# A recommender's attention kernel without a loop: one pair of first-layer banks, a base in PSUM, slots laid out in two halves

## The chip, the cores and the metric

One Trainium2 chip, of which the program uses one core. The metric is the device time in microseconds (us). A core has five engines with a queue each: PE (TensorE, matrix multiplies; PEld is its loading of weights), DVE (VectorE), ACT (ScalarE), POOL (GpSimd) and SP (SyncE, which here only issues transfers). They wait for one another through semaphores.

## The reference

For 512 rows, each with 200 earlier items and a 0/1 mask, `uid`, `mid`, `cat` and the items' own `mid` and `cat` are looked up in tables with 64 columns:

```python
u = user_table[uid]
cur = concat([mat_table[mid], cat_table[cat]], axis=1)                    # 512 x 128
hist = concat([mat_table[historical_mid], cat_table[historical_cat]], axis=2)   # 512 x 200 x 128
comb = concat([cur_e, hist, cur_e - hist, cur_e * hist], axis=2)          # cur_e: cur for every item
h = sigmoid(comb @ lau_w1 + lau_b1)            # 256 columns
h = sigmoid(h @ lau_w2 + lau_b2)               # 128 columns
aw = (h @ lau_w3 + lau_b3)[..., 0]
scores = softmax(where(mask == 1, aw, NEG)) * mask
lau = einsum('bt,bte->be', scores, hist)
hmean = sum over t of mask * hist / sum of mask
x = _bn(concat([u, cur, lau, hmean]))          # batch norm over the 512 rows
# then two layers with batch norm and leaky relu, 448 -> 512 -> 256, and one to 2 columns
```

## The kernel before

**Folding.** `comb @ lau_w1` of one row is a product of its items with a matrix that is this row's own: `w_base + w_prod * cur` (w_base is block 1 minus block 2 of lau_w1, w_prod block 3), and a bias per row. DVE makes this matrix, `w_row` (128x256), with one `scalar_tensor_tensor` per row (line 1162); its two inputs with 256 columns, `w_prod` and `w_base`, lie in SBUF.

**Tiling.** Only items whose mask is 1 are kept. The rows are ranked by their number of kept items, and 16 rows with ranks from different classes make a *unit*: 32 units, 13 tiles of 128 slots each. A unit has four *quarters* of four rows (one row in each group of 32 slots), so there are 128 quarters. The plan for ranked rows is `SORTED`; a second one, `GENERAL`, is for masks that don't fit and isn't executed with these inputs.

**Stages.** Work is laid out by hand as a pipeline over *ticks*, one per quarter, and `walk` (line 373) calls `tick` on every engine in the same order. In tick t PE does, in this order: the first layer of quarter t-2 (`ps_z1`, line 620: two halves m of the 256 columns, four rows each), the scores of t-4 (line 632), the transposes of the gathered tiles of t-1 (line 642), in every fourth tick the pooling of a unit (line 653), the second layer of t-3 (line 662), and last the one-hot products of quarter t (line 676), which look up categories by multiplication. ACT does the two Tanh (lines 847 and 867) and copies of transposes (line 858). DVE sums the one-hot products' parts (line 1116), makes the one-hot codes (line 1131), in some ticks the mask and softmax steps (lines 1147, 1154, 1123, 1125, 1138), and then `w_row` for t-1 (line 1162). POOL gathers table rows, 128 per instruction, 18 gathers per unit (line 477), into a ring of four units; SP brings the categories to all partitions (`cat_rows`, line 410).

**The loop.** The first `peel` units (8, so 32 ticks) are written out; the remaining 24 run in a loop of six passes with 16 ticks each, on each of PE, DVE, ACT and SP. POOL writes out 4 units and loops over the rest. Six ticks to drain the pipeline follow.

**First-layer banks.** PSUM has eight banks. `ps_z1` has four of them, two pairs; quarters alternate between the pairs, and PE waits at quarter q for ACT's Tanh of quarter q-2 (line 615).

**Slots.** Items must be laid out in slots before they can be gathered. The rows of the first 8 units are laid out before the pipeline starts. Those of units 8 and up are prepared by DVE during ticks 1 to 19, in pieces after its ticks (`prepare`, `start_group`, `shift_group`, `end_group`: lines 1036 to 1085, integer instructions with 600 elements). After tick 20 (`SPREAD`) PE lays both kinds (category and material) out with 96 products into a pair of `ps_z1` banks (line 596); after tick 21 (`TURN`) ACT copies the categories (line 912), DVE transposes both kinds (line 1101), and PE and ACT wait for these. ACT's `copy_idx` takes the indices for unit n at tick 4n-8, and POOL gathers by them. SP stores the later categories after its tick 31.

**The end.** After the last unit comes the network on `x` (lines 584, 800, 808), whose first layer uses all four `ps_z1` banks, and four scatters of the result (line 575).

Of the kernel before, what the change touches and what calls it, by code (L numbers as in the profile page):

```python
# [10 lines left out]
ALU = mybir.AluOpType  # L11
# [37 lines left out]
def firsts(widths):  # L49
    return [[(sum(widths[b][g] for b in range(a)), widths[a][g]) for g in range(G)] for a in range(4)]  # L50


SORTED = Plan(units=S, halves=1, tiles=(range(0, 4), range(4, 7), range(7, 10), range(10, 13)),
              by_product=(2, 2, 2, 2), windows=firsts(WIDTHS), peel=8, ring=4, pairs=2)
GENERAL = Plan(units=2 * S, halves=2, tiles=tuple(range(4 * a, 4 * a + 4) for a in range(4)),
# [36 lines left out]
def rec_kernel(nc, r_uid, r_mid, r_cat, r_historical_mid, r_historical_cat, r_mask, user_table,  # L92
# [10 lines left out]
    with ctx:  # L103
# [152 lines left out]

        ps_hist = bank("ps_hist")
        ps_z1 = [[bank(f"ps_z1_{k}_{m}") for m in range(M1)] for k in range(2)]
        ps_z2 = bank("ps_z2")
        ps_soft = bank("ps_soft")  # L260
# [48 lines left out]
        shared_done = sem("shared_done")  # L309
        setup_done = sem("setup_done")  # L310
        user_flipped = sem("user_flipped")
        user_ready = sem("user_ready")
# [46 lines left out]

        PACK, SPREAD, TURN = 19, 20, 21  # L360

# [11 lines left out]
        def walk(eng, plan, tick, then=None):  # L373
            quarters = 4 * plan.units
            peel = 4 * plan.peel
            for t in range(peel):
                tick(At(plan, 0, t))
                if then is not None:
                    then(t)
            with eng.Fori(peel // BODY, quarters // BODY) as i:  # L380
                for j in range(BODY):
                    tick(At(plan, i, j))
            for t in range(quarters, quarters + LAG):
                tick(At(plan, 0, t))
# [18 lines left out]
        def spread_loop(sp, plan):  # L403
# [20 lines left out]
            else:  # L424
# [6 lines left out]
                sp.wait_ge(cat_stored, 16 * G * 2)  # L431
            for t in range(4 * plan.peel):
                tick(At(plan, 0, t))
            if plan.halves == 1:
                store(1, SINCE[1], S)
            with sp.Fori(4 * plan.peel // BODY, 4 * plan.units // BODY) as i:
                for j in range(BODY):
                    tick(At(plan, i, j))
# [41 lines left out]
        def gather_loop(pool, plan):  # L480
# [15 lines left out]

            for n in range(BODY // 4):
                unit(0, n)
            with pool.Fori(1, 4 * plan.units // BODY) as i:
                for j in range(BODY // 4):  # L500
                    unit(i, j)
# [102 lines left out]
        def tensor_loop(pe, plan):  # L604
# [4 lines left out]
            def tick(t):  # L609
                z = t.ago(2)  # L610
                if z.within:

                    wait(pe, hist_taken, z.q + 1)
                    wait(pe, w_row_ready, z.q + 1)
                    wait(pe, t1_ready, M1 * (z.q - 1))
                    for m in range(M1):
                        at = 0
                        for g in range(G):
                            first, width = plan.windows[z.a][g]
                            last = pe.matmul(ps_z1[z.two][m][:, at:at + width], w_row[:, z.two, g, m * P:(m + 1) * P],  # L620
                                             hist_t[:, z.pair, g, first:first + width], start=True, stop=True)
                            at += width
                        last.then_inc(z1_done, 1)
# [58 lines left out]
                if isinstance(t.q, int) and t.q in early:  # L682
                    pe.wait_ge(x0_ready, 2)
                    pe.wait_ge(t1_ready, M1 * quarters)
                    pe.wait_ge(loaded_mlp, LOADED_MLP)
                    for m in early[t.q]:
                        mlp1(pe, m, range(0, 2))

            def then(t):
                if plan.halves == 1 and t == SPREAD:  # L690
                    pe.wait_ge(tok_ready, 2)
                    pe.wait_ge(t1_ready, M1 * (t - 1))
                    for kind in (1, 0):
                        spread(pe, ps_z1[t % 2][kind], kind, GROUPS[1], sorted_window)
                if plan.halves == 1 and t == TURN:
                    pe.wait_ge(slots_turned, 4)
                    pe.wait_ge(small_ready, 2)

            walk(pe, plan, tick, then)
# [119 lines left out]
        def scalar_loop(act, plan):  # L819
# [14 lines left out]
            def tick(t):  # L834
# [3 lines left out]
                if z.within:  # L838
                    wait(act, z2_done, z.q - 1)
                    for m in range(M1):  # L840
# [4 lines left out]
                        for g in range(G):  # L845
                            width = plan.windows[z.a][g][1]
                            last = act.activation(t1[:, z.two, m, at:at + width], ps_z1[z.two][m][:, at:at + width],  # L847
                                                  ACT.Tanh, scale=0.5,
                                                  bias=z1_bias[:, m, bass.ds(z.row(g), 1)])
                            at += width  # L850
# [58 lines left out]
            def then(t):  # L909
                if plan.halves == 1 and t == TURN:  # L910
                    act.wait_ge(slots_spread, 3)
                    act.activation(cat_small[:, 1, 0:per_unit * W], ps_z1[SPREAD % 2][1][:, 0:per_unit * W],
                                   ACT.Copy).then_inc(small_ready, 1)
                    act.wait_ge(slots_turned, 4)

# [117 lines left out]
        HALF_SHIFTS = [range(0)] * 3 + [range(half, half + 1) for half in range(2 * BITS)]  # L1033
        assert len(HALF_SHIFTS) == PACK < SPREAD < TURN < 4 * (SORTED.peel - SORTED.ring) + 8

# [58 lines left out]

        def turn_slots(dve, turn, banks, width):

            for kind in (1, 0):
                dve.wait_ge(slots_spread, 2 * turn + 2 - kind)
                if kind == 1:
                    dve.wait_ge(small_ready, turn + 1)  # L1100
                dve.transpose(turned[:, kind, turn, 0:width], banks[kind][:, 0:width]).then_inc(slots_turned, 1)

        def vector_loop(dve, plan):
# [5 lines left out]
            def tick(t):  # L1109
# [49 lines left out]
                if z.within:  # L1159
                    wait(dve, z1_done, M1 * (z.q - 1))  # L1160
                    for g in range(G):
                        last = dve.scalar_tensor_tensor(out=w_row[:, z.two, g, :], in0=w_prod,  # L1162
                                                        scalar=cur_t[:, bass.ds(z.row(g), 1)],
                                                        in1=w_base[:, :], op0=ALU.mult, op1=ALU.add)
                    last.then_inc(w_row_ready, 1)
# [16 lines left out]
            def then(t):  # L1182
# [13 lines left out]
                if t == PACK:  # L1196
                    end_group(dve, group_chain, 1)
                if t == TURN:
                    turn_slots(dve, 1, ps_z1[SPREAD % 2], width)

            if plan.halves == 2:
# [14 lines left out]
                for h in range(2):  # L1216
                    turn_slots(dve, h, ps_z1[h], width)
                dve.wait_ge(levels_ready, 2)
            else:
                turn_slots(dve, 0, ps_z1[0], width)  # L1220
            walk(dve, plan, tick, then)
# [147 lines left out]
```

## Time and profile before

| | us |
|---|---|
| median of 3 runs without the profiler (lowest, highest) | 887.33 (887.0, 887.76) |
| the profiled execution's own time | 892.57 |
| its span, from the first to the last instruction | 890.6 |
| PE busy (share of the span) | 815.2 (92%) |
| DVE busy | 632.7 (71%) |
| POOL busy | 610.8 (69%) |
| ACT busy | 445.0 (50%) |

The profiled execution took 892.57 us, of which the span's 890.6 us are instructions. Busy time is time in which an engine executes; register, branch and semaphore instructions don't count. A matmul's end is modelled, so that a busy PE isn't always a PE at its peak. Times in the rows below are us from the span's start. In a timeline, equal instructions that follow each other are one row with their count, and the bracket at the end tells how long the engine sat idle before the row and what released it; "issue" is an engine that waited for nothing that the profile shows. The name `ps_z` stands for the banks `ps_z1` and `ps_z2`, `t` for `t1`, `t2` or `x1`, and `w_raw` for the tensor in which `w_prod` lies.

### The profile page before, as it was taken

The page shows a single profiled execution, that of the slowest core. Times are in us where ns is not written, and L with a number is a line of the kernel's source. Part 1 is how long each engine was busy: PE and PEld are TensorE (multiplying, and loading weights), DVE is VectorE, ACT ScalarE, POOL GpSimd, SP SyncE. Part 2 cuts the span into 40 slices and gives each one's busy share as a digit, 9 for nine tenths or more (in the row PEclk, how much of TensorE's full clock was granted, in tenths as well). Part 3 has the DMA queues.
Part 4 walks back from the last instruction along what each step waited for, and adds up shares of the span by engine and source line. Part 5 has one row for each costly group of instructions (what it writes and reads, how often), then busy time and mean ns, then how long its engine had stood idle before and what let it go on. Part 6 is the DMA issues. An engine that isn't in the chain of part 4 may idle for free. (4 is left out here: it accounts for less than half of the span.)

```text
span 890.6 us, 22995 instructions
## 1 busy us (share of the span) xinstructions
PE 815.2 (92%) x7403; PEld 648.5 (73%) x7403; DVE 632.7 (71%) x2148; ACT 445.0 (50%) x1460; POOL 610.8 (69%) x662
## 2 busy tenths in 40 slices
PE   3788999999999998999899989999899989999871
PEld 2376777788888887888788878888688878888431
DVE  8488989857777775777577766777577757777251
ACT  4125545545555554555455545555455545555310
POOL 6387777777777777777777777777777777770001
PEclk9879999999999999999899999999899989999985
DMA  7232222233233333223333243333333423230000
GB/s 174 21 50 35 34 35 33 37 36 41 36 39 38 39 38 39 40 37 38 39 36 38 38 41 37 39 39 38 39 38 37 38 38 38 39 27 5 1 0 0
DMA packets 45637, 33.05 MB, mean 37 GB/s; under 512 B 17965, under 2 KB 35245, under 8 KB 45485
## 3 DMA queue, kind: packets, MB, share of 16 engines
q0 software_dynamic: 18944, 19.31, 23.0%
q1 hardware_dynamic: 26397, 11.50, 5.4%
q8 instruction: 71, 1.16, 0.5%
q14 instruction: 81, 0.66, 0.3%
q10 hardware_dynamic: 144, 0.41, 0.1%
HBM read 31.07 MB, written 0.11 MB: 35 GB/s over the span
## 5 line engine op out<-in xcount | busy, mean ns | idle before, releaser
L477 POOL DMA_INDIRECT hist<-in_L_rec_mat_table,idx_ring x416 | 426.3, 1025 | 138.5 <-issue 126.5
L847 ACT ACTIVATE t<-ps_z,z_bias 128x102 f32<-128x102 f32 (+12 forms) x1024 | 259.2, 363 | 225.9 <-PE ps_z L620 224.9
L620 PE MATMUL ps_z<-hist_t,w_row 128*128 128x102 f32 (+12 forms) x2048 | 258.2, 280 | 17.4 <-issue 16.5
L620 PEld LDWEIGHTS ps_z<-hist_t,w_row 128*128 128x128 f32 x2048 | 245.4, 196 | 20.5 <-issue 19.4
L1131 DVE TENSOR_SCALAR one_hot<-cat_rows,cat_id 125x256 bf16<-125x256 f16 x1024 | 215.6, 299 | 13.3 <-issue 8.4
L1162 DVE SCALAR_TENSOR_TENSOR w_row<-w_raw,cur_t,w_base 128x256 f32<-128x256 f32 x512 | 211.3, 472 | 0.0
L676 PEld LDWEIGHTS ps_hist<-cat_part,one_hot 125*128 125x128 bf16 x2048 | 175.6, 100 | 43.7 <-issue 36.0
L662 PE MATMUL ps_z<-t,w_sb 128*128 128x403 f32 (+3 forms) x512 | 207.1, 528 | 0.0
L676 PE MATMUL ps_hist<-cat_part,one_hot 125*128 125x192 bf16 x2048 | 192.8, 248 | 2.4 <-ACT hist_t L858 2.1
L477 POOL DMA_INDIRECT hist<-in_L_rec_cat_table,idx_ring x160 | 159.9, 999 | 48.8 <-issue 48.8
L1116 DVE TENSOR_REDUCE hist<-ps_hist 128x128 f32<-128x384 f32 x128 | 71.3, 557 | 129.1 <-PE ps_hist L676 107.0
L867 ACT ACTIVATE t<-ps_z,z_bias 128x462 f32<-128x462 f32 (+3 forms) x128 | 77.9, 609 | 127.7 <-PE ps_z L662 127.7
L662 PEld LDWEIGHTS ps_z<-t,w_sb 128*128 128x128 f32 x512 | 88.6, 193 | 48.4 <-issue 31.5
L642 PE MATMUL ps_hist<-ident,hist 128*128 128x128 f32 x416 | 75.5, 296 | 7.8 <-DMA hist<-in_L_rec_mat_table,idx_ring 7.8
L858 ACT ACTIVATE hist_t<-ps_hist 128x384 f32<-128x384 f32 (+1 forms) x128 | 72.0, 562 | 10.6 <-PE ps_hist L642 10.6
L642 PEld LDWEIGHTS ps_hist<-ident,hist 128*128 128x128 f32 x416 | 44.3, 143 | 29.3 <-issue 15.8
L575 POOL DMA_INDIRECT out<-result,origin x4 | 3.9, 981 | 74.5 <-DVE result L1344 73.6
L632 PE MATMUL ps_soft<-t,w_alt 128*32 128x102 f32 (+12 forms) x1024 | 50.6, 269 | 0.5 <-ACT t L867 0.5
L653 PE MATMUL ps_pool<-hist,weights 128*32 128x128 f32 x832 | 36.4, 291 | 0.1
L1176 DVE TENSOR_TENSOR pooled_t<-ps_pool,inv_sum 128x16 f32 (+1 forms) x64 | 9.7, 185 | 32.7 <-PE ps_pool L670 32.7
L632 PEld LDWEIGHTS ps_soft<-t,w_alt 128*32 128x32 f32 x1024 | 20.4, 109 | 14.5 <-issue 1.7
L1138 DVE RECIPROCAL inv_sum<-ps_pool 128x32 f32<-128x32 f32 x32 | 11.4, 356 | 26.9 <-PE ps_pool L653 23.8
(168 smaller groups left out, 415.1 us busy)
## 6 DMA issues: line engine op xcount, KB each, us to landing
cat_rows<-cat_slots SPq DMA_DIRECT2D x128, 62.5 KB
hist<-in_L_rec_mat_table,idx_ring POOLq DMA_INDIRECT x416, 3.5
hist<-in_L_rec_cat_table,idx_ring POOLq DMA_INDIRECT x160, 2.7
mw<-in_L_rec_mlp_w SPq DMA_DIRECT2D x1, 768.0 KB
w_raw<-in_L_rec_lau_w SPq DMA_DIRECT2D x1, 512.0 KB, 6.0
mw<-in_L_rec_mlp_w SPq DMA_DIRECT2D x1, 512.0 KB
tok_raw<-in_r_mask ACTq DMA_DIRECT2D x1, 400.0 KB, 3.3
tok_raw<-in_r_historical_mid SPq DMA_DIRECT2D x1, 400.0 KB, 4.9
```

Of the source, the lines that this page charges most:

```text
L477: pool.indirect_dma_start(dst, None, table[:, :], bass.IndirectOffsetOnAxis(idx, axis=0)).then_inc(done, 16)
L620: last = pe.matmul(ps_z1[z.two][m][:, at:at + width], w_row[:, z.two, g, m * P:(m + 1) * P], hist_t[:, z.pair, g, first:first + width], st ...
L632: last = pe.matmul(ps_soft[W * g:W * (g + 1), first:first + width], w3_alt[:, :, :].rearrange("p i x -> p (i x)"), t2[:, z.two, at:at + wi ...
L642: last = pe.transpose(ps_hist[:, k * P:(k + 1) * P], hist[:, z.slot, u, :], ident[:, :])
L662: last = pe.matmul(ps_z2[:, 0:total], w2_sb[:, m, :], t1[:, z.two, m, 0:total], start=(m == 0), stop=(m == M1 - 1))
L676: last = pe.matmul(ps_hist[:, u * 3 * E:(u + 1) * 3 * E], one_hot[:, t.two, chunk, u * P:(u + 1) * P], cat_part[:, chunk, :, :].rearrange( ...
L847: last = act.activation(t1[:, z.two, m, at:at + width], ps_z1[z.two][m][:, at:at + width], ACT.Tanh, scale=0.5, bias=z1_bias[:, m, bass.ds ...
L858: act.activation(hist_t[:, z.pair, :, W * tiles.start:W * tiles.stop].rearrange("p g (u c) -> p u g c", c=W), ps_hist[:, 0:P * len(tiles)] ...
L867: act.activation(t2[:, z.two, 0:total], ps_z2[:, 0:total], ACT.Tanh, bias=z2_bias[:, :], scale=0.25).then_inc(t2_ready, 1)
L1116: dve.tensor_reduce(hist[:, z.slot, last - count:last, E:D], ps_hist[:, 0:count * 3 * E].rearrange("p (u a e) -> p u e a", a=3, e=E), AX.X ...
L1131: last = dve.tensor_scalar(one_hot[:, t.two, chunk, 0:count * P], cat_rows[:, t.load, 0:count * P], cat_id[0:KP, chunk:chunk + 1], None, A ...
L1162: last = dve.scalar_tensor_tensor(out=w_row[:, z.two, g, :], in0=w_prod, scalar=cur_t[:, bass.ds(z.row(g), 1)], in1=w_base[:, :], op0=ALU. ...
```

## The change

- `SORTED.peel` becomes 32: all 128 ticks are written out on every engine, POOL's gathers too, and no loop is left in this plan.
- The first layer uses one pair of banks, `ps_z1[0]`, for all quarters. PE therefore waits, for each half m on its own, for ACT's Tanh of the same half of the quarter just before.
- `ps_base`, one of the two banks that come free, takes a copy of `w_base`, made by DVE before its first tick; line 1162 reads its second input there and no longer in SBUF.
- `ps_slots`, the other one, is where the later slots are laid out: the categories after tick 20, the material after tick 22. DVE transposes them after ticks 21 and 23; ACT copies the categories after tick 21 and waits for the transposes after tick 23.
- The network's early products wait for the last `w_row` and for the transposed slots, since they write to these banks.

```diff
-              by_product=(2, 2, 2, 2), windows=firsts(WIDTHS), peel=8, ring=4, pairs=2)
+              by_product=(2, 2, 2, 2), windows=firsts(WIDTHS), peel=S, ring=4, pairs=2)
...
+        ps_base, ps_slots = ps_z1[1]
...
-        PACK, SPREAD, TURN = 19, 20, 21
+        PACK, SPREAD = 19, (22, 20)
...
-            with eng.Fori(peel // BODY, quarters // BODY) as i:
-                for j in range(BODY):
-                    tick(At(plan, i, j))
+            if peel < quarters:
+                with eng.Fori(peel // BODY, quarters // BODY) as i:
+                    for j in range(BODY):
+                        tick(At(plan, i, j))
...
-            for t in range(4 * plan.peel):
+            for t in range(4 * SINCE[1] if plan.halves == 1 else 4 * plan.peel):
                 tick(At(plan, 0, t))
             if plan.halves == 1:
                 store(1, SINCE[1], S)
+                for t in range(4 * SINCE[1], 4 * S):
+                    tick(At(plan, 0, t))
+                return
...
-            for n in range(BODY // 4):
+            for n in range(min(plan.peel, plan.units)):
                 unit(0, n)
+            if plan.peel == plan.units:
+                return
...
-                    wait(pe, t1_ready, M1 * (z.q - 1))
                     for m in range(M1):
+                        wait(pe, t1_ready, M1 * (z.q - 1) + m + 1)
                         at = 0
                         for g in range(G):
                             first, width = plan.windows[z.a][g]
-                            last = pe.matmul(ps_z1[z.two][m][:, at:at + width], w_row[:, z.two, g, m * P:(m + 1) * P],
+                            last = pe.matmul(ps_z1[0][m][:, at:at + width], w_row[:, z.two, g, m * P:(m + 1) * P],
...
+                    pe.wait_ge(w_row_ready, quarters)
+                    pe.wait_ge(slots_turned, 4)
                     for m in early[t.q]:
                         mlp1(pe, m, range(0, 2))
 
             def then(t):
-                if plan.halves == 1 and t == SPREAD:
+                if plan.halves == 1 and t == SPREAD[1]:
                     pe.wait_ge(tok_ready, 2)
-                    pe.wait_ge(t1_ready, M1 * (t - 1))
-                    for kind in (1, 0):
-                        spread(pe, ps_z1[t % 2][kind], kind, GROUPS[1], sorted_window)
-                if plan.halves == 1 and t == TURN:
-                    pe.wait_ge(slots_turned, 4)
+                    spread(pe, ps_slots, 1, GROUPS[1], sorted_window)
+                if plan.halves == 1 and t == SPREAD[0]:
+                    pe.wait_ge(slots_turned, 3)
                     pe.wait_ge(small_ready, 2)
+                    spread(pe, ps_slots, 0, GROUPS[1], sorted_window)
...
-                if plan.halves == 1 and t == TURN:
+                if plan.halves == 1 and t == SPREAD[1] + 1:
                     act.wait_ge(slots_spread, 3)
-                    act.activation(cat_small[:, 1, 0:per_unit * W], ps_z1[SPREAD % 2][1][:, 0:per_unit * W],
+                    act.activation(cat_small[:, 1, 0:per_unit * W], ps_slots[:, 0:per_unit * W],
                                    ACT.Copy).then_inc(small_ready, 1)
+                if plan.halves == 1 and t == SPREAD[0] + 1:
                     act.wait_ge(slots_turned, 4)
...
                     wait(dve, z1_done, M1 * (z.q - 1))
+                    if isinstance(z.q, int) and z.q == 0:
+                        dve.wait_ge(base_ready, 1)
                     for g in range(G):
                         last = dve.scalar_tensor_tensor(out=w_row[:, z.two, g, :], in0=w_prod,
                                                         scalar=cur_t[:, bass.ds(z.row(g), 1)],
-                                                        in1=w_base[:, :], op0=ALU.mult, op1=ALU.add)
+                                                        in1=ps_base[:, 0:H1], op0=ALU.mult, op1=ALU.add)
...
-                if t == TURN:
-                    turn_slots(dve, 1, ps_z1[SPREAD % 2], width)
+                for kind in (1, 0):
+                    if t == SPREAD[kind] + 1:
+                        turn_slots(dve, 1, kind, ps_slots, width)
...
+            dve.wait_ge(setup_done, M1)
+            dve.tensor_copy(ps_base[:, 0:H1], w_base[:, :]).then_inc(base_ready, 1)
             walk(dve, plan, tick, then)
```

## Rows read from the trace of the kernel before

**Rows 1.** windows, steady part; us, busy by engine, PEclk (granted clock), DMA share, GB/s

```profile
206.63:252.28 45.65, 45.65 (x439) 37.43 (x438) 34.27 (x121) 26.11 (x88) 35.09 (x35) 1.00 0.31 38
297.92:320.74 22.82, 22.82 (x220) 18.71 (x219) 17.46 (x61) 13.06 (x44) 17.34 (x19) 1.00 0.30 38
320.74:371.35 50.61, 47.67 (x439) 38.90 (x438) 34.65 (x121) 26.28 (x88) 38.72 (x40) 0.97 0.31 39
...
723.54:752.00 28.46, 26.02 (x221) 21.32 (x220) 17.33 (x61) 13.27 (x44) 21.76 (x23) 0.88 0.29 38
206.63:804.16 597.53, 584.10 (x5476) 477.83 (x5475) 431.68 (x1501) 327.67 (x1100) 456.45 (x457) 0.98 0.32 38
```

**Rows 2.** timeline, loop's first turn; start us, us, instructions [idle before <-releaser]

```profile
341.20 3.55 PE L620 MATMUL ps_z<-hist_t,w_row 128*128 128x97 f32 x16 [2.68 <-issue]
...
342.97 0.56 DVE L1116 TENSOR_REDUCE hist<-ps_hist 128x128 f32<-128x384 f32 x1 [4.84 <-issue]
```

**Rows 3.** waits of POOL, whole span; us in total, times, longest us

```profile
POOL hist L477 <- issue: 175.2, 575, 0.3
```

**Rows 4.** timeline, the last gather (POOL) and the transposes (PE) that use it

```profile
801.23 1.01 POOL L477 DMA_INDIRECT hist<-in_L_rec_mat_table,idx_ring  x1 [0.30 <-issue]
...
824.00 0.55 PE L642 MATMUL ps_hist<-ident,hist 128*128 128x128 f32 x3
```

**Rows 5.** groups by line, POOL in 190:803, then 338.5:345; busy us, mean ns

```profile
L477 POOL DMA_INDIRECT hist<-in_L_rec_mat_table,idx_ring x340 | 339.1, 997 | 103.6 <-issue 103.6
...
L477 POOL DMA_INDIRECT hist<-in_L_rec_mat_table,idx_ring x4 | 3.8, 942 | 1.2 <-issue 1.2
```

**Rows 6.** timeline, two gathers (POOL) and what DVE does beside each

```profile
381.24 1.67 POOL L477 DMA_INDIRECT hist<-in_L_rec_mat_table,idx_ring  x1 [0.31 <-issue]
...
380.42 1.67 DVE L1162 SCALAR_TENSOR_TENSOR w_row<-w_raw,cur_t,w_base 128x256 f32<-128x256 f32 x4
...
289.53 0.95 POOL L477 DMA_INDIRECT hist<-in_L_rec_cat_table,idx_ring  x1 [0.30 <-issue]
...
290.23 0.59 DVE L1154 CUSTOM_DVE_ANT_0 neg_scores<-ps_soft,mask_term 128x416 f32<-128x416 f32 x1 [0.24 <-DVE mask_term L1147]
```

**Rows 7.** windows, the ramp from tick 4 to tick 24 (columns as rows 1)

```profile
71.41:206.63 135.22, 125.97 (x1286) 102.08 (x1285) 112.17 (x353) 68.70 (x222) 105.26 (x99) 0.97 0.29 36
```

**Rows 8.** timeline of the ramp: first and last long gather, one wait

```profile
58.80 4.15 POOL L477 DMA_INDIRECT hist<-in_L_rec_mat_table,idx_ring  x1 [0.30 <-issue]
...
162.46 2.25 POOL L477 DMA_INDIRECT hist<-in_L_rec_mat_table,idx_ring  x1 [0.30 <-issue]
...
125.69 1.41 POOL L477 DMA_INDIRECT hist<-in_L_rec_mat_table,idx_ring  x1 [0.30 <-issue]
...
129.43 0.81 PE L642 MATMUL ps_hist<-ident,hist 128*128 128x128 f32 x4 [1.68 <-DMA hist<-in_L_rec_mat_table,idx_ring]
```

**Rows 9.** timeline, PE at the layout of the later slots

```profile
176.85 7.19 PE L596 MATMUL ps_z<-tok,perm 128*32 128x126 f32 x192
...
190.56 2.04 PE L620 MATMUL ps_z<-hist_t,w_row 128*128 128x126 f32 x16 [0.85 <-DVE turned L1101]
```

**Rows 10.** timeline, ACT's Tanh of one quarter and PE's next first layer

```profile
254.81 2.03 ACT L847 ACTIVATE t<-ps_z,z_bias 128x102 f32<-128x102 f32 x8 [1.37 <-PE ps_z L620]
...
259.11 1.96 PE L620 MATMUL ps_z<-hist_t,w_row 128*128 128x126 f32 x16
```

**Rows 11.** the page's groups, row weights: busy us, mean ns of one, idle before

```profile
L1162 DVE SCALAR_TENSOR_TENSOR w_row<-w_raw,cur_t,w_base 128x256 f32<-128x256 f32 x512 | 211.3, 472 | 0.0
```

**Rows 12.** timeline, row weights (DVE) of one quarter and PE's use of them

```profile
199.45 1.67 DVE L1162 SCALAR_TENSOR_TENSOR w_row<-w_raw,cur_t,w_base 128x256 f32<-128x256 f32 x4
...
201.43 1.96 PE L620 MATMUL ps_z<-hist_t,w_row 128*128 128x97 f32 x16
```

**Rows 13.** waits of PE in 45:190; us in total, times, longest us

```profile
PE ps_z L620 <- issue: 2.6, 4, 0.8
```

**Rows 14.** timeline, DVE's first one-hot codes, of tick 0

```profile
44.58 1.66 DVE L1131 TENSOR_SCALAR one_hot<-cat_rows,cat_id 125x256 bf16<-125x256 f16 x8 [4.86 <-DMA cat_rows<-cat_slots]
```

More of the change, by code:

```diff
@@ L310, in rec_kernel @@
         setup_done = sem("setup_done")
+        base_ready = sem("base_ready")
         user_flipped = sem("user_flipped")
@@ L846, in tick @@
                             width = plan.windows[z.a][g][1]
-                            last = act.activation(t1[:, z.two, m, at:at + width], ps_z1[z.two][m][:, at:at + width],
+                            last = act.activation(t1[:, z.two, m, at:at + width], ps_z1[0][m][:, at:at + width],
                                                   ACT.Tanh, scale=0.5,
@@ L1033, in rec_kernel @@
         HALF_SHIFTS = [range(0)] * 3 + [range(half, half + 1) for half in range(2 * BITS)]
-        assert len(HALF_SHIFTS) == PACK < SPREAD < TURN < 4 * (SORTED.peel - SORTED.ring) + 8
+        assert len(HALF_SHIFTS) == PACK < SPREAD[1] < SPREAD[0] - 1 < 4 * (SINCE[1] - SORTED.ring) + 6
         def prepare(dve, chain, tok_group):
@@ L1093, in level_slots, with turn_slots @@
                                            in1=exps[:, :], op0=ALU.mult, op1=ALU.add))
[L1095 to L1101, printed above, removed]
+        def turn_slots(dve, turn, kind, bank, width):
+            dve.wait_ge(slots_spread, 2 * turn + 2 - kind)
+            if kind == 1:
+                dve.wait_ge(small_ready, turn + 1)
+            dve.transpose(turned[:, kind, turn, 0:width], bank[:, 0:width]).then_inc(slots_turned, 1)
         def vector_loop(dve, plan):
@@ L1216, in vector_loop @@
                 for h in range(2):
-                    turn_slots(dve, h, ps_z1[h], width)
+                    for kind in (1, 0):
+                        turn_slots(dve, h, kind, ps_z1[h][kind], width)
                 dve.wait_ge(levels_ready, 2)
             else:
-                turn_slots(dve, 0, ps_z1[0], width)
+                for kind in (1, 0):
+                    turn_slots(dve, 0, kind, ps_z1[0][kind], width)
+            dve.wait_ge(setup_done, M1)
+            dve.tensor_copy(ps_base[:, 0:H1], w_base[:, :]).then_inc(base_ready, 1)
             walk(dve, plan, tick, then)
```

## The prediction

> **What bounds the kernel now.** I first cut the span into units (four ticks) with the view of windows. Outside a few places a unit takes 22.82 us, written out (45.65 for two) as well as inside the loop, and PE is busy in every microsecond of it at full granted clock, while DVE has 17.5, POOL 17.3 and ACT 13.1 [rows 1]. So PE sets the pace, and a unit can't get shorter by this change; only lost time can go. The lost time has three places.
>
> The loop's turns. From tick 24 to tick 124 there are 25 units: 597.53 us, where 25 x 22.82 = 570.5 would do. The 27.0 us between them stand in five stretches, the first 50.61 instead of 45.65, the last 28.46 instead of 22.82, with the granted clock down to 0.97 and 0.88 [rows 1]; the other three cost 5.7, 4.5 and 6.2 by the same view. Each lies where the loop jumps back. The timeline there shows who is late: DVE stands 4.84 us with nothing to wait for, and PE 2.68; then PE's first layer takes 3.55 [rows 2], where the same work takes 1.96 elsewhere [rows 12].
>
> The ramp. From tick 4 to tick 24 five units take 135.22 us at a mean clock of 0.97 [rows 7], so 135.22 - 114.1 = 21.1 us are lost. 7.19 are the layout of the later slots and 0.85 the wait for their transposes [rows 9]. The remaining 13.1 are mostly waits for gathers, as at tick 13, where PE waits 1.68 [rows 8], with a slower clock behind the long ones, and some lateness of DVE.
>
> POOL, nearly a second bound. Its gathers run one after the other with 0.3 us between, 575 times, and wait for nothing [rows 3]: 0.997 + 0.305 = 1.302 each, 23.4 us for 18, more than PE's 22.82 [rows 5]. It keeps up only because PE loses time at the turns. The last gather ends at 802.24 and PE uses it at 824.00, a lead of 21.8 [rows 4]; where PE had to wait, the lead was 129.43 - 127.10 = 2.3 [rows 8]. So with POOL as it is, PE can win 19.4 us and no more. But beside an idle DVE a gather takes 0.942 [rows 5], and what stretches it is line 1162: 1.67 us beside four row weights, 0.95 beside mask steps with one input from PSUM and one from SBUF [rows 6].
>
> **The change, part by part.** *No loop.* It removes the five jumps: -27.0. Nothing else fills their place as long as PE's work is continuous, as in the eight written-out ticks of 206.63:252.28 [rows 1]. POOL's own jumps cost nothing before (longest gap 0.3, [rows 3]), so writing them out gives nothing. SP's order stays, with its store after tick 31.
>
> *w_base in PSUM.* Line 1162 then has one input of 256 columns in SBUF and one in PSUM, as line 1154 has, beside which gathers aren't stretched. A gather falls to 0.945 + 0.305 = 1.25 us, 18 of them to 22.5 us: below PE's 22.82. The 470 gathers after 190 us (340 by [rows 5], 130 of categories at the same mean) end 470 x 0.052 = 24.4 us sooner, so the last at about 778 even without the ramp's gain, against PE's need at 824.00 - 32.9 = 791; a lead of 13, and PE stays the bound. In the ramp, DVE also runs integer steps that hold gathers up, and these stay. There four long gathers, from 4.15 us at 58.80 to 2.25 us at 162.46 [rows 8], begin under row weights and are caught by the integer steps that follow; without the first hold each would be over before, and POOL one gather further: 4 x 1.25 = 5.0. PE waits for gathers there, so I take -5.0. The bounds are 0 (the integer steps catch the next gather instead) and 13.1 (the whole loss).
>
> The row weights themselves take 0.472 each now [rows 11]. The trace has none with this input in PSUM. Scaled by columns, line 1154 (416 in 0.59, [rows 6]) and the sum of line 1116 (384 in 0.56 from PSUM, [rows 2]) give 0.36 and 0.37; the other bound is 0.56, the whole of the longer sum. I take 0.47, as now, since 256 columns in 0.47 are already dearer per column than these. In the tick with the mask steps the weights are ready at 201.12 and PE uses them at 201.43 [rows 12]: 0.31 to spare, and the other ticks have more. At 0.56 a quarter's four come 0.36 later, which costs 0.05 per unit (1.6 in all) and up to 0.36 in each of the four quarters of the ramp in which PE waited for them [rows 13]: +3.0. At 0.36 these four gain 0.44 each: -1.8.
>
> The Trainium skill speaks against this edit: "VectorE: DVE Perf Modes", section on the TRN2 errata, gives a VectorE instruction a fixed part of 58 cycles from SBUF and 120 from PSUM. As an estimate by that page a weight takes 65 ns longer and a quarter 0.26, still inside the 0.31, with up to 1.0 us lost in the ramp, so 855.6. The rows above don't show such a surcharge: the PSUM readers cost less per column.
>
> *The copy into ps_base.* One instruction with 256 columns, at most 0.56 by the same bound. It stands before DVE's first one-hot codes, which wait 4.86 us for a transfer [rows 14], and ACT has made the biases that it waits for before the copy of categories that DVE's first transposes wait for. Nothing; 0.56 if that transfer came early.
>
> *One pair of banks.* PE's first layer now waits for the Tanh of the quarter just before. That ends at 256.84; PE begins the next quarter at 259.11 [rows 10]: 2.3 us to spare, more for the second half of the columns. Behind PE's wait stand all its other products, so if ACT were late, the lateness would come out in full, at most a Tanh of 2.0 per quarter. One more wait instruction per quarter: the loop had more bookkeeping than the written-out ticks and ran at the same 22.82 [rows 1]. Nothing.
>
> *Slots in two halves.* The same 192 records of PE, 7.19 [rows 9], now in two places. PE's wait of 0.85 goes: after tick 22 it needs the transpose of the categories, which DVE makes after its tick 21, a tick of over 5 us earlier. ACT's wait moves to after tick 23; behind it stand the Tanh of quarter 22 and the indices of unit 8 at tick 24, and the transpose that it waits for is one of about 0.56, in DVE's idle time of that tick. POOL takes those indices units later. So -0.85, bounds -0.85 and +1. The network's new waits are for things done at least a tick before.
>
> Sum: 27.0 + 5.0 + 0.85 = 32.9 us off the profiled execution's 892.57, which makes 859.7. The median without the profiler is 0.9941 of that time: **854.6 us**.
>
> **The rivals.**
>
> *Gathers stay slow.* If line 1162 stretches gathers as before (its first input and its scalar still come from SBUF), POOL ends at 802.24 and PE is held by it, which leaves 19.4 of the gain: 873.2, or 868.0 in the median's scale. Against it stand the gathers beside line 1154 [rows 6]; for it, that no row shows exactly this form.
>
> *The code itself is late, not the jump.* If the stalls come from fetching instructions wherever the code goes, writing it out keeps them, and only 5.85 go: 881.5. Against it: 16 ticks inside a pass and the straight ticks before the loop show no stall [rows 1].
>
> *Slower: row weights become the bound.* They are DVE's last work in a tick and PE's first need in the next one. If reading PSUM makes each longer by d, all four quarters of a unit could lose 4d - 0.31. This cancels the gain from 16d - 1.24 = 32.9/31, that is d = 0.14, and at d = 0.20 (0.67 us each) it costs 31 x 1.96 = 60.8: 920.5, or 915 in the median's scale. Against it: 416 columns with PSUM take 0.59 [rows 6].
>
> **How the numbers follow.** The forecast gets 0.77, with its own range from 847 (the whole ramp loss goes: 41.0) to 863 (no gain in the ramp and weights at 0.56: 24.8). Slow gathers get 0.14, late code 0.05, the slower rival 0.03, and 0.01 is left for no change. About 0.2% is what a measurement of this kernel can tell from no change. So faster 0.96, same 0.01, slower 0.03. The range 847 to 868.5 takes in the first rival and leaves out the others. If the profiler's 5.2 us all lay in the turns, the gain would be 27.7 and the time 859.6, inside it.
>
> **What would show it.** Right: windows of 22.82 per unit from tick 24 to 124, with the clock at 1.00 and no DVE row that sat idle over 3 us on "issue"; line 477 at a mean near 0.95 after 190 us and last gather near 775; line 1162 between 0.36 and 0.56; the ramp's window near 129; the layout as two runs of about 3.6 without a wait after them. Wrong: PE waiting for gathers after tick 30 (slow gathers), PE's first layer with "issue" idle in each tick with mask steps (row weights), or for ACT (one pair of banks), or gaps at steady distances in straight code.

## The result, and the profile after

The changed kernel takes 862.68 us (median of 4 runs, 860.33 to 864.09) against 887.16 (886.86 to 887.76) for the kernel before in the same session: a ratio of 0.9704 [0.9667, 0.9741], 24.5 us less. The forecast was 854.6, with a range from 847 to 868.5. So the time lies in the range and on the forecast side, but 8.1 us above the forecast.

The profiled executions tell it differently: 892.57 before and 861.52 after, 31.05 apart, where the prediction's sum said 32.9. Some 6 of the 8 us therefore lie between a profiled execution and a median, not in the trace that was read. The page of the changed kernel (busy us and share by engine, granted clock in 40 slices, the two queues that bring instructions, and two groups):

```profile
span 859.7 us, 20721 instructions
PE 799.0 (93%) x7403; PEld 636.1 (74%) x7403; DVE 629.3 (73%) x2149; ACT 443.0 (52%) x1458; POOL 581.3 (68%) x662
PEclk9879999999999999999999999999999999999985
q8 instruction: 62, 1.02, 0.5%
q14 instruction: 47, 0.39, 0.2%
...
L484 POOL DMA_INDIRECT hist<-in_L_rec_mat_table,idx_ring x416 | 401.3, 965 | 140.0 <-issue 126.2
L1175 DVE SCALAR_TENSOR_TENSOR w_row<-w_raw,cur_t,ps_z 128x256 f32<-128x256 f32 x512 | 207.9, 466 | 0.0
```

PE is busy 16 us less than before, with the same products: what went is waits and products at a lower clock. The row weights (line 1162 before, 1175 now, their second input now `ps_z`, a bank) take 466 ns against 472 in [rows 11].

The windows of the changed kernel, cut at the starts of ticks 4, 24, 28, 36, 40 and 124 (us, busy by engine, PEclk, DMA share, GB/s), answer to [rows 1, 7]:

```profile
72.13:201.99 129.86, 123.19 (x1287) 100.59 (x1286) 112.59 (x354) 68.36 (x222) 99.52 (x100) 1.00 0.34 38
201.99:247.62 45.63, 45.63 (x439) 37.42 (x438) 33.94 (x121) 26.11 (x88) 34.54 (x36) 1.00 0.36 39
270.44:293.44 23.00, 23.00 (x220) 18.73 (x219) 17.01 (x61) 13.06 (x44) 17.52 (x19) 1.00 0.42 41
201.99:772.73 570.74, 570.74 (x5477) 467.78 (x5475) 427.91 (x1501) 326.41 (x1099) 432.41 (x454) 1.00 0.36 38
```

The 25 units take 570.74 us, with PE busy in all of it at full clock; before they took 597.53 at 0.98. One unit of 23.00 is the only one that isn't 22.82. The two spans differ by 30.9: +0.72 up to tick 4, -5.36 in the ramp, -26.79 in the steady part, +0.53 behind it.

The groups of POOL's gathers from 190 to 803 us of the changed kernel answer to [rows 5]:

```profile
L484 POOL DMA_INDIRECT hist<-in_L_rec_mat_table,idx_ring x336 | 320.1, 953 | 102.4 <-issue 102.4
L484 POOL DMA_INDIRECT hist<-in_L_rec_cat_table,idx_ring x129 | 122.8, 952 | 39.3 <-issue 39.3
```

And the timeline of the changed kernel (start, us, instructions) shows the places of [rows 4, 6, 9, 10, 12]:

```profile
172.67 3.86 PE L605 MATMUL ps_z<-tok,perm 128*32 128x126 f32 x96
176.46 2.03 PE L629 MATMUL ps_z<-hist_t,w_row 128*128 128x102 f32 x16
...
187.46 3.86 PE L605 MATMUL ps_z<-tok,perm 128*32 128x126 f32 x96
191.25 2.02 PE L629 MATMUL ps_z<-hist_t,w_row 128*128 128x91 f32 x16
...
194.31 1.65 DVE L1175 SCALAR_TENSOR_TENSOR w_row<-w_raw,cur_t,ps_z 128x256 f32<-128x256 f32 x4
...
196.78 1.96 PE L629 MATMUL ps_z<-hist_t,w_row 128*128 128x97 f32 x16
...
200.99 1.55 DVE L1175 SCALAR_TENSOR_TENSOR w_row<-w_raw,cur_t,ps_z 128x256 f32<-128x256 f32 x4
...
202.12 0.94 POOL L484 DMA_INDIRECT hist<-in_L_rec_mat_table,idx_ring  x1 [0.30 <-issue]
...
255.62 2.10 ACT L858 ACTIVATE t<-ps_z,z_bias 128x126 f32<-128x126 f32 x8 [1.83 <-PE ps_z L629]
...
259.78 1.95 PE L629 MATMUL ps_z<-hist_t,w_row 128*128 128x91 f32 x16
...
772.86 0.94 POOL L484 DMA_INDIRECT hist<-in_L_rec_mat_table,idx_ring  x1 [0.30 <-issue]
...
792.56 0.55 PE L651 MATMUL ps_hist<-ident,hist 128*128 128x128 f32 x3
```

The gather at 202.12 began while row weights were running (200.99 to 202.54) and took 0.94; the one of [rows 6] began in the same way and took 1.67. From 200 to 800 us 129 gathers begin like this in either kernel: before they take 1.104 on the mean and up to 2.07, in the changed kernel 0.942 and at most 0.95. A gather that had begun before the row weights did was not stretched in the kernel before either (0.969 on the mean, at most 1.07).

The last gather ends at 773.80, and PE needs it at 792.56. The layout is two runs, and PE goes on behind each without a wait. A Tanh ends at 257.72, 2.06 ahead of the next first layer on the single pair; row weights end at 195.96, 0.82 ahead of theirs.

In the ramp something is still lost. The waits of PE from 45 to 190 us in the changed kernel (us in total, times, longest):

```profile
PE ps_hist L651 <- DMA hist<-in_L_rec_mat_table,idx_ring: 4.3, 2, 2.3
PE ps_z L629 <- issue: 3.3, 3, 1.4
PE ps_hist L685 <- ACT hist_t L869: 3.1, 3, 1.4
```

The wait of line 629 on "issue" is for row weights: they end at 74.93 and 87.95, and PE goes on at 75.03 and 88.05. The gathers of the material from 40.5 to 170 us, in the kernel before and in the changed one:

```profile
L477 POOL DMA_INDIRECT hist<-in_L_rec_mat_table,idx_ring x65 | 76.8, 1181 | 31.5 <-issue 19.5 <-ACT idx_ring L830 12.0
L484 POOL DMA_INDIRECT hist<-in_L_rec_mat_table,idx_ring x69 | 70.8, 1026 | 34.3 <-issue 20.4 <-ACT idx_ring L841 13.9
```

Together with those of the categories 90 gathers fall into this stretch before and 96 after; the longest takes 2.49, against 4.15 in [rows 8].

### The profile page after: what moved, and what is told of

Read it like the earlier page. It is cut to its first block and busy times, and to the rows that moved or that the text cites. A ratio compares the mean times of both kernels' runs of the same rounds, so it can differ in the third digit from the quotient of the medians.

```text
span 859.7 us, 20721 instructions
## 1 busy us (share of the span) xinstructions
PE 799.0 (93%) x7403; PEld 636.1 (74%) x7403; DVE 629.3 (73%) x2149; ACT 443.0 (52%) x1458; POOL 581.3 (68%) x662
## 3 DMA queue, kind: packets, MB, share of 16 engines
q8 instruction: 62, 1.02, 0.5%
## 5 line engine op out<-in xcount | busy, mean ns | idle before, releaser
L484 POOL DMA_INDIRECT hist<-in_L_rec_mat_table,idx_ring x416 | 401.3, 965 | 140.0 <-issue 126.2
L629 PE MATMUL ps_z<-hist_t,w_row 128*128 128x102 f32 (+12 forms) x2048 | 251.5, 276 | 4.0 <-issue 3.8
L629 PEld LDWEIGHTS ps_z<-hist_t,w_row 128*128 128x128 f32 x2048 | 239.4, 192 | 6.1 <-issue 6.1
L1175 DVE SCALAR_TENSOR_TENSOR w_row<-w_raw,cur_t,ps_z 128x256 f32<-128x256 f32 x512 | 207.9, 466 | 0.0
L671 PE MATMUL ps_z<-t,w_sb 128*128 128x403 f32 (+3 forms) x512 | 203.4, 520 | 0.0
L484 POOL DMA_INDIRECT hist<-in_L_rec_cat_table,idx_ring x160 | 156.0, 975 | 48.7 <-issue 48.7
L662 PE MATMUL ps_pool<-hist,weights 128*32 128x128 f32 x832 | 34.0, 276 | 0.1
L1165 DVE CUSTOM_DVE_ANT_0 neg_scores<-ps_soft,mask_term 128x416 f32<-128x416 f32 x32 | 18.9, 592 | 17.8 <-PE ps_soft L641 10.3
```

The source lines that it names most:

```text
L484: pool.indirect_dma_start(dst, None, table[:, :], bass.IndirectOffsetOnAxis(idx, axis=0)).then_inc(done, 16)
L629: last = pe.matmul(ps_z1[0][m][:, at:at + width], w_row[:, z.two, g, m * P:(m + 1) * P], hist_t[:, z.pair, g, first:first + width], start= ...
L671: last = pe.matmul(ps_z2[:, 0:total], w2_sb[:, m, :], t1[:, z.two, m, 0:total], start=(m == 0), stop=(m == M1 - 1))
```

## The experiments

The question was where the gap between 31 us in the profiles and 24.5 in the medians lies, and whether each part pays for what the prediction said. The theories about the gap: the profiled execution always draws out the turns (A), the one that was read happened to be long (B), or profiling adds a constant time (C). Each run is compared with the kernel before on its own chip. Where a cost over the changed kernel is given for a session that didn't have it, its time there is taken as 0.9704 of the kernel before; the interval of that ratio is worth 3.3 us either way in each such cost.

**e1_before_again**: the kernel before, unchanged.

> The kernel before, unchanged. The prediction took the profiled execution (892.57 us) as 0.6% too long throughout. Theory A, that the profiled execution draws out the loop's turns: again about 892 with 27 us lost in the five turns, while the runs stay at 887. Theory B, that the shown execution was a long one by chance: the profiled execution comes out at 886 to 888, and the stretch that became shorter (the turns, or the ramp between tick 4 and tick 24, 135.2 us there) is the one that varies. Theory C, a constant addition by the profiler: 892 again, with turns and ramp as before, the 5 us spread over all units (22.82 can't show it, since only profiled executions are seen).

888.79 us (10 runs, 882.74 to 891.75), ratio 0.9997 [0.9973, 1.0021]; its profiled execution took 889.07. Its windows, three of the five units with a turn and then the 25 units, and its last gather with the transposes that use it:

```profile
322.79:350.54 27.75, 24.61 (x221) 20.02 (x220) 16.59 (x60) 13.31 (x44) 21.34 (x22) 0.94 0.34 37
419.04:446.36 27.32, 24.65 (x221) 20.22 (x220) 17.26 (x61) 13.22 (x44) 20.91 (x22) 0.94 0.29 38
...
705.86:732.98 27.12, 24.64 (x220) 20.12 (x219) 17.43 (x61) 13.23 (x44) 20.79 (x21) 0.94 0.29 37
208.67:801.44 592.77, 579.66 (x5476) 475.00 (x5475) 431.72 (x1501) 327.37 (x1100) 455.51 (x451) 0.99 0.31 38
...
809.96 1.06 POOL L477 DMA_INDIRECT hist<-in_L_rec_mat_table,idx_ring  x1 [0.30 <-issue]
...
821.27 0.55 PE L642 MATMUL ps_hist<-ident,hist 128*128 128x128 f32 x3
```

The turns cost 592.77 - 570.5 = 22.3 here, not 27.0, while ticks 4 to 24 took 135.35 against 135.22. B holds: the same program has turns of 4.1 to 4.9 in this execution and of 4.5 to 6.2 in the one that the prediction read. A and C fall, since both would have shown about 892 again. The last gather ends at 811.02 here and PE uses it at 821.27: a lead of 10.2, where [rows 4] had 21.8. So POOL's room, which the prediction put at 19.4, was also that of one execution.

**e2_unroll_only** (of the kernel before): everything written out, two pairs of banks, `w_base` in SBUF, slots at once.

```diff
-              by_product=(2, 2, 2, 2), windows=firsts(WIDTHS), peel=8, ring=4, pairs=2)
+              by_product=(2, 2, 2, 2), windows=firsts(WIDTHS), peel=S, ring=4, pairs=2)
...
```

> The kernel before with all ticks written out and nothing else: both pairs of first-layer banks, w_base in SBUF, slots laid out at once after tick 20. Theory of the prediction: POOL's gathers stay at 1.30 us each, 23.4 per unit, so POOL becomes the bound; the lead of the gathers over PE falls to about 2.3 us near the end and PE waits there; last gather near 802, time 868 to 873. Rival: POOL is no bound, all the turns' loss comes back, 860 to 865, units at 22.82 to the end.

875.02 us (5 runs, 871.6 to 879.78), 0.985 [0.9825, 0.9874]: 13.6 less, not the 22 that the turns cost, and 2 above the 868 to 873 expected. Windows of it (one early unit, then the last six):

```profile
340.48:363.30 22.82, 22.82 (x220) 18.71 (x219) 17.21 (x61) 13.13 (x44) 17.64 (x18) 1.00 0.30 38
646.68:790.83 144.15, 137.88 (x1316) 112.27 (x1314) 102.65 (x361) 79.31 (x263) 111.22 (x109) 1.00 0.30 35
```

and its waits of PE and groups of POOL, over the steady part:

```profile
PE ps_hist L648 <- DMA hist<-in_L_rec_mat_table,idx_ring: 12.9, 23, 1.6
...
L481 POOL DMA_INDIRECT hist<-in_L_rec_mat_table,idx_ring x319 | 328.3, 1029 | 97.3 <-issue 97.3
```

Without the turns PE catches POOL up. From then on a unit takes 144.15 / 6 = 24.0, and PE waits for gathers 23 times. The bound that the prediction worked out for POOL is there, and tighter than worked out: in the profiled execution (879.78, the longest of the five) these gathers take 1.029 against 0.997 in [rows 5], and the last one ends at 809.32, not near 802.

**e3_loop_kept** (of the changed kernel): the loops back on all engines, everything else as changed.

```diff
-              by_product=(2, 2, 2, 2), windows=firsts(WIDTHS), peel=S, ring=4, pairs=2)
+              by_product=(2, 2, 2, 2), windows=firsts(WIDTHS), peel=8, ring=4, pairs=2)
...
```

> The changed kernel with the loops put back (8 units written out, then six passes of 16 ticks), so w_base in PSUM, one pair of banks and the halved layout alone. Theory of the prediction: the turns cost what they did, only the ramp gains, 4.6 to 6 us: 881 to 883. Gathers at about 0.95 us, last one near 775, lead near 40 us at the end. Rival, that the gain is PSUM's and the loop's cost is hidden by something else: below 875.

884.31 us (12 runs, 878.85 to 889.12), 0.9968 [0.9949, 0.9987]: 4.3 less, 1.3 above the 881 to 883 expected. Windows of its profiled execution (878.85, the shortest of the twelve): the ramp, and one unit with a turn.

```profile
71.47:200.13 128.66, 123.12 (x1286) 100.58 (x1285) 113.01 (x354) 68.27 (x222) 98.79 (x99) 1.00 0.30 38
410.62:436.25 25.63, 23.21 (x220) 18.62 (x219) 16.10 (x58) 13.40 (x45) 19.40 (x21) 1.00 0.30 39
```

The ramp's gain is there without the written-out code. The changed kernel on this chip would take 862.3, so the five turns cost 22.0, or 4.4 each on the median.

**e4_base_sbuf** (of the changed kernel): only line 1175 reads `w_base` in SBUF again.

```diff
-                                                        in1=ps_base[:, 0:H1], op0=ALU.mult, op1=ALU.add)
+                                                        in1=w_base[:, :], op0=ALU.mult, op1=ALU.add)
```

> The changed kernel with line 1175 reading w_base from SBUF again (the copy into ps_base is still made and not used). Theory of the prediction: gathers are stretched again (1.30 us each), POOL is the bound, 868 to 873, and the ramp loses its 4.6 us as well. Rival, that the place of w_base doesn't matter once the loop is gone: 862 as the changed kernel.

874.19 us (6 runs, 868.98 to 879.74), 0.9846 [0.9807, 0.9886]. The waits of PE and the groups of POOL, over its steady part:

```profile
PE ps_hist L651 <- DMA hist<-in_L_rec_mat_table,idx_ring: 5.9, 8, 1.4
...
L484 POOL DMA_INDIRECT hist<-in_L_rec_mat_table,idx_ring x324 | 325.0, 1003 | 98.8 <-issue 97.8 <-ACT idx_ring L841 0.6 <-PE ps_pool L662 0.3
```

One operand's place is worth 12 us here, and the gathers' mean goes from 953 back to 1003. In the profiled execution the ramp takes 133.93 instead of 129.86, and the 25 units 577.64 instead of 570.74. The Trainium skill, "SBUF — State Buffer", section "Who interferes with whom", says that a VectorE instruction with two SBUF inputs contends with a GpSimd instruction that reads SBUF. The gathers that begin under row weights agree: 1.104 on the mean before and 1.094 here, 0.942 in the changed kernel. Written out alone gained 13.6 and the other edits alone 4.3, together 17.9; both at once gained 24.5 in the first session and 26.8 in the last. The rest, 7 to 9 us, exists only together: without the turns POOL binds, and without the faster gathers the turns' time can't be kept.

**e5_loop_dve, e6_loop_pe, e7_loop_act** (of the changed kernel): the loop on one engine alone, where `walk` gets a new argument and writes out only 8 units. The line of e5; those of e6 and e7 have `pe` and `act`.

```diff
-            walk(dve, plan, tick, then)
+            walk(dve, plan, tick, then, 8)
...
```

> The changed kernel with only DVE's ticks 32 to 127 put back in the loop (six passes, five turns); PE, ACT, POOL and SP stay written out. With all loops the changed kernel took 22.0 us more (884.3 against 862.3 in the scale of this chip), 4.4 per turn. Theory D, that the engines stand at a turn side by side, each for its own new instructions, and the latest one sets the price: DVE stood longest (4.84 us, PE 2.68), so DVE alone costs 17 to 22: 879 to 884. Rival S, that the engines' waits add up, or that they slow each other by fetching at the same moment: DVE alone costs half or less, below 873.

876.06 us (4 runs, 874.87 to 881.25), 0.9879 [0.9828, 0.993]. One of its units with a turn, and the wait of DVE over the steady part:

```profile
410.71:436.07 25.36, 23.03 (x220) 18.61 (x219) 15.98 (x58) 13.74 (x45) 19.14 (x21) 1.00 0.31 37
...
DVE hist L1127 <- issue: 16.7, 5, 3.8
```

A turn costs 2.5 in its unit and 0.5 in the next one, at full clock. The value expected, 879 to 884, was too high: DVE stands still 3.3 per turn and some of that is caught up.

> The changed kernel with only PE's ticks 32 to 127 in the loop. Theory D: PE's own stand of 2.7 us per turn plus 1.6 for the first layer at half clock behind it, 5 x 4.3 = 21, so 880 to 884, although DVE's loop costs about as much by itself; the two together cost hardly more than one. Rival S: below 873, and this and the run with DVE's loop add up to the 22 of all loops.

882.46 us (10 runs, 878.48 to 888.18), 0.9934 [0.9905, 0.9963], inside the 880 to 884 expected. Two units with a turn, and the wait of PE:

```profile
315.48:341.49 26.01, 23.06 (x221) 18.73 (x220) 17.01 (x61) 13.06 (x44) 19.70 (x21) 1.00 0.40 39
...
505.61:532.83 27.22, 24.66 (x220) 20.25 (x219) 17.03 (x61) 13.16 (x44) 20.52 (x23) 0.94 0.39 39
...
PE ps_z L629 <- issue: 12.3, 5, 3.0
```

> The changed kernel with only ACT's ticks 32 to 127 in the loop. Theory D: ACT has 43% of idle time and at most 2 us between its work and PE's need, so a stand of its own of 3 to 5 us per turn comes out only in part: 0 to 2.5 per turn, 862 to 875. Rival S as above: a third of 22, about 869.

864.42 us (4 runs), 0.9733 [0.9687, 0.9779], about 2 above the changed kernel, which is within the 3.3: ACT's turns are mostly hidden in its idle time.

One engine alone costs 13.7 (DVE), 20.1 (PE) and 2.0 (ACT), in sum 35.8, where all loops together cost 22.0. The stalls lie beside each other, and PE's, with the lower clock behind it, makes nearly the whole price. The timeline of [rows 2] suggested DVE, which stood longest there.

**e8_norm_later, e9_after_again, e10_norm_again.** In the ramp of the changed kernel PE waits three times for row weights, 3.3 in all. e8 moves the batch norm of the first two input blocks, which DVE does in between, from ticks 4 and 6 to 21 and 23 (and ACT's step for it from 5 to 23).

```diff
...
-                if isinstance(t.q, int) and t.q == 4:
+                if isinstance(t.q, int) and t.q == (21 if plan.halves == 1 else 4):
                     dve.wait_ge(user_ready, 1)
                     moments(dve, own_chain, 0, [user_t[:, :], cur_t[:, :]])
-                if isinstance(t.q, int) and t.q == 6:
+                if isinstance(t.q, int) and t.q == (23 if plan.halves == 1 else 6):
```

> The changed kernel with the batch norm of the first two input blocks (DVE's moments of tick 4 and scaling of tick 6, ACT's square root of tick 5) moved to ticks 21 and 23, where DVE and ACT wait for PE's slot layout (4.4 and 3.7 us idle there). Theory R, that DVE's overload is what the ramp still loses beside the layout (PE waits 1.42, 1.07 and 0.86 us for row weights at ticks 4 to 7): 1 to 3 us less than the changed kernel, PE's waits for line 629 in the ramp gone. Rival G, that gathers bound the ramp whatever DVE does: PE waits for gathers instead and the time is the same, 862 in the scale of this chip.

861.22 us (6 runs, 859.59 to 862.71), 0.9693 [0.9657, 0.9728]. The waits of PE from 45 to 190 us in it:

```profile
PE ps_hist L651 <- DMA hist<-in_L_rec_mat_table,idx_ring: 7.2, 5, 2.5
PE ps_hist L685 <- ACT hist_t L869: 2.2, 2, 1.4
```

The waits for row weights are gone, and PE waits 7.2 for gathers instead of 4.3 (6.0 in e9's execution of the changed kernel). The changed kernel (e9) and this one (e10) ran again on one chip.

> The changed kernel again, beside the next two on the same chip. Expected from its first ratio (0.9704) and the median before on this chip (888.7): 862.4. If the turns really cost 22 on the mean and the ramp gives 4.5, the gain is 26 to 27 here: 862. If the first ratio was off, up to the 32.9 of the prediction: 856.

> The kernel with the batch norm moved to ticks 21 and 23 again. Its profile had row-weight waits gone and gather waits in their place (leads of 2.3 to 3.0 us at nearly every tick of the ramp). Rival G, that gathers bound the ramp: 0 to 1.5 us below the changed kernel in the same call. Theory R: 2 to 3 us below.

e9: 860.79 us (5 runs), 0.9686 [0.9664, 0.9708]. e10: 862.36 us (6 runs), 0.9697 [0.9673, 0.9721]. The two can't be told apart, so no version better than the changed kernel was found. The 1 to 3 us expected of it didn't show: of what is taken from DVE's side, much comes back as waits for gathers (8.2 in e10).

**e11_no_shifts** (of the changed kernel): DVE's 16 shifting steps of ticks 3 to 18 left out. The later slots then hold other rows, as many of them, so the result differs.

```diff
-                if t < PACK:
-                    for half in HALF_SHIFTS[t]:
-                        shift_group(dve, group_chain, 1, half // 2, (half % 2,))
```

> The changed kernel without DVE's 16 shifting steps of ticks 3 to 18 (line 1220 and what it calls), which compact the kept items of the later rows; so other rows are gathered, as many as before, and the result isn't the reference's. If these integer steps are what still holds gathers up in the ramp: gathers there at 0.95 to 0.98 us, no waits for them after tick 8, the ramp's window from 129.9 down to 122 to 125, and 5 to 8 us less than the changed kernel. Rival, that the ramp is bound by PE's own start and DVE's other work: less than 2 us.

857.16 us (4 runs, 855.56 to 857.64), 0.9651 [0.9625, 0.9676], 3.6 below e9. Its window of ticks 4 to 24, its waits of PE from 45 to 190 and its gathers from 40.5 to 170, with those of e9 below them:

```profile
72.02:196.81 124.79, 122.55 (x1286) 100.55 (x1285) 90.70 (x313) 68.19 (x222) 94.68 (x99) 1.00 0.35 39
...
PE ps_hist L651 <- DMA hist<-in_L_rec_mat_table,idx_ring: 2.7, 2, 2.4
PE ps_z L629 <- issue: 0.7, 2, 0.4
...
L484 POOL DMA_INDIRECT hist<-in_L_rec_mat_table,idx_ring x73 | 71.6, 981 | 35.6 <-issue 21.3 <-ACT idx_ring L841 13.7 <-PE ps_pool L662 0.6
...
L484 POOL DMA_INDIRECT hist<-in_L_rec_mat_table,idx_ring x67 | 71.8, 1072 | 34.1 <-issue 19.8 <-ACT idx_ring L841 14.3
```

In e9 the ramp took 130.5 and the same gathers 1072 on the mean. So DVE's integer steps do hold gathers up in the ramp, as the prediction said of the part that stays. In the medians the steps cost 3.6, against 5 to 8 expected; the profiled ramps differ by 5.7. How much of it is the gathers' isn't separated, since DVE is also less busy without the steps (90.70 against 112.38 in the ramp): PE's waits for gathers fall from 6.0 to 2.7, those for row weights from 2.6 to 0.7.

## Why the prediction was right or wrong

**What bounds the kernel.** Right. PE's 22.82 per unit is the floor, the lost time lay in the turns and the ramp, and POOL was a second bound close behind (e2, e4). How close was less sure than the 19.4 us of room: the lead was 21.8 in one execution and 10.2 in another (e1).

**The turns: the mechanism was right, the size was not.** All five went and nothing took their place: 570.74 for the 570.5 worked out. But 27.0 is the cost in one execution, which was a long one. Another execution has 22.3 (e1), and the medians of e3 and the changed kernel give 22.0.

**The scaling by 0.9941.** This is the step that failed. The profiled execution stood 5.2 us above the median, and the prediction spread this over the whole kernel, the straight code included. But a profiled execution has no such surplus by rule: it stands 1.2 below the median for the changed kernel, 0.3 above in e1, 4.8 above in e2 and 5.5 below in e3. In the one that was read, the surplus lay mostly in the turns (27.0 against 22.3 in e1, so 4.7 of the 5.2) and went with them, so it had been counted twice, once in the 27.0 and once in the factor. Against the profiled execution the sum was 859.7, 1.8 too low; the factor took off 5.1 more. The text named this case (all 5.2 in the turns: a gain of 27.7, 859.6) but kept it as a remark inside the range; the later session's 860.79 is close to it. In the first session the gain is another 3 us smaller, and what that is stays open within the spread of runs.

**The ramp.** Right within 1.2: tick 24 begins 4.64 earlier, where -5.0 and -0.85 were forecast, and by 170 us POOL is six gathers further (four in e9), where four were forecast. Half of the ramp's 5.36 is PE's own work at a higher clock: 123.19 busy at 1.00 instead of 125.97 at 0.97, which the prediction named among the losses and didn't price. What was too favourable: PE's two layouts take 3.86 each, not 3.6, so the split gives back half of the wait that it removes. Against steady ticks, ticks 20 and 22 are 9.46 and 9.42 instead of 5.50 and 5.46, 7.92 too long; the one layout and its wait cost 8.37, so 0.45 were won. Row weights cost PE 3.3 in the ramp here and 2.6 in e9, against 2.6 in [rows 13]: no change, as forecast.

**Gathers released by the operand in PSUM.** Right in place and size: 0.953 for the 0.945 taken from one row beside one mask step, and the last gather at 773.80 for "near 775". That row could hardly carry it, as the gather at 289.53 [rows 6] overlaps the mask step by 0.25 us only; the 129 gathers that begin under row weights do. e4 shows that this edit carries 12 us once the loop is gone. It is also the rival with slow gathers, built: 873.2 in the profiled execution's scale, 868.0 after the factor; measured were 874.19, and 872.74 in its profiled execution, with the last gather ending at 800.66 for 802.24. Here too the sum held and the factor did not. That it held so closely is in part luck, as the last gather ended at 802.24 in one execution of the kernel before and at 811.02 in another.

**Row weights reading PSUM.** Right: 466 ns, against 0.47 taken and bounds of 0.36 and 0.56. By the Trainium skill, "VectorE: DVE Perf Modes", section on the TRN2 errata, they would have become an estimated 65 ns longer. Here they are 6 ns shorter, and the measurement decides: this form has no surcharge when its second input moves to PSUM.

**One pair of banks, the copy into a bank, the split's other waits.** Nothing, as forecast: no row of PE waiting for a Tanh, and 2.06 us to spare. Tick 4 begins at 71.41 and 73.32 in two executions of the kernel before, at 72.13 and 72.77 in two of the changed one, so that no cost of the copy can be seen.

**The rivals.** Late code falls: 100 ticks of straight code stand still nowhere. The slower one falls with the 466 ns.

## What to carry to other kernels

A loop's turn is measured in several executions before its cost is taken off: it is the most variable thing in this kernel, and a surplus of the profiled execution over the median belongs first to what varies, not to every term alike. When a stall goes, look for the engine that the stall had been letting keep up; here the two edits gained 17.9 us apart and 24.5 to 26.8 together. An operand's place can matter more through another engine's transfers than through its own instruction.

## What was not expected of the hardware

- The price of a turn differs within and between executions of one program: units with a turn took 25.63 at a mean granted clock of 1.00 (e3), 26.9 to 27.8 at 0.94 (e1) and 28.46 at 0.88 [rows 1]. At 1.00 only the standing still is paid; where the clock fell behind it, 1 to 3 us come on top. Why it falls in some turns and not in others was not tried.
- Engines' turns don't add up: 13.7, 20.1 and 2.0 alone, 22.0 together.
- Written out 128 times, the changed program fetched fewer bytes of instructions than the loop: 1.02 and 0.39 MB on its two queues. The same lines of the page of the kernel before (packets, MB, share):

```profile
q8 instruction: 71, 1.16, 0.5%
q14 instruction: 81, 0.66, 0.3%
```
